# The order of row stores and loads at the start of an attention stage

## What was changed

In the first steps of the attention, SyncE's order of issue is another. `put_rows` of half-group 1 moves from behind the loads of group 2 to ahead of group 1's load of v and of all loads of group 2, and `put_rows` of half-group 2 from behind the loads of group 3 to ahead of them. Everything else is the same.

```diff
         lead.load_ones(sp, 1)
         lead.load_qk(sp, 0, 1)
         store_rest(sp)
+        lead.put_rows(sp, 0, 1)
         lead.load_v(sp, 0, 1)
         lead.load_ones(sp, 2)
         lead.load_ones(sp, 3)
         lead.load_qk(sp, 0, 2)
         lead.load_v(sp, 0, 2)
-        lead.put_rows(sp, 0, 1)
+        lead.put_rows(sp, 0, 2)
         lead.load_qk(sp, 0, 3)
         lead.load_v(sp, 0, 3)
-        lead.put_rows(sp, 0, 2)
```

## What the kernel has to compute

```python
qh = proj(layernorm(x), w_q, b_q); kh = proj(ctx, w_k, b_k); vh = proj(ctx, w_v, b_v)
scores = jnp.einsum('bhsd,bhtd->bhst', qh, kh) / np.sqrt(32)
attn = jax.nn.softmax(scores, axis=-1)
out = jnp.einsum('bhst,bhtd->bhsd', attn, vh)
```

## Baseline

| what | value |
|---|---|
| median of 3 runs | 1903.71 us (1901.38 to 1904.84) |
| profiled execution | 1900.85 us, span 1899.1 us |
| PE busy | 1850.7 us, 97% |
| DVE busy | 1449.6 us, 76% |
| POOL busy | 1079.7 us, 57% |
| ACT busy | 1071.6 us, 56% |
| chain that ended last | PE 89%, DMA 3%, POOL 2% |
| PE's waits for the rows | 13.5 us, once |

### One profiled run, no edit

One profiled execution on the slowest core, in us unless ns is written; L12 is line 12 of the kernel. 1 busy time (PEld: TensorE's weight loads), 2 busy tenths in 40 slices (PEclk: granted clock), 3 DMA queues, 4 the chain that ended last, 5 costly groups with the idle time before them and its releaser, 6 DMA issues.

```text
span 1899.1 us, 26596 instructions
## 1 busy us (share of the span) xinstructions
PE 1850.7 (97%) x9314; PEld 1234.7 (65%) x9314; DVE 1449.6 (76%) x2510; ACT 1071.6 (56%) x1895; POOL 1079.7 (57%) x429
## 2 busy tenths in 40 slices
PE   7999997999999999999999999999999999999997
PEld 6888885455555555555555544777888888888886
DVE  6455765788888788888888866767797888888976
ACT  4222223566666666666666675656655755655654
POOL 1000003799999999989989885774333433333332
PEclk9999999999999999999999999999999999999999
DMA  7658549323344444433334213993011110210110
GB/s 271 229 213 244 210 159 220 79 63 66 65 83 90 90 90 84 90 72 67 66 72 90 101 60 109 321 332 107 23 45 47 43 44 22 67 44 22 45 45 24
DMA packets 120693, 200.08 MB, mean 105 GB/s; under 512 B 11126, under 2 KB 43894, under 8 KB 120054
## 3 DMA queue, kind: packets, MB, share of 16 engines
q1 hardware_dynamic: 120572, 198.58, 36.4%
HBM read 122.43 MB, written 75.50 MB: 104 GB/s over the span
## 4 chain that ended last, share of the span: by engine, by line
PE 89%; DMA 3%; POOL 2%; ACT 1%; SPq 1%; DVE 1%; issue 1%; DVEq 0%; POOLq 0%
PE att_sm L230 14%; PE prj_pj L599 13%; PE att_st L908 12%; PE att_o L922 12%; PE att_st L1766 9%; PE att_sm L1766 9%; PE att_den L935 4%; PE att_den L1786 3%; PE att_sm L1786 3%; PE att_st L1786 3%; PE att_o L1786 3%; DMA mrg_xt<-in_x 2%; ACT att_probs L832 1%; POOL mrg_xt L1158 1%; PE prj_tp L613 1%
## 5 line engine op out<-in xcount | busy, mean ns | idle before, releaser
L237 DVE TENSOR_REDUCE att_mx<-att_sm 128x1 f32<-128x512 f32 x1024 | 627.0, 683 | 159.1 <-PE att_sm L230 159.1
L832 ACT ACTIVATE att_probs<-att_st 128x512 f32<-128x512 f32 x1024 | 523.0, 606 | 277.5 <-PE att_st L908 274.1
L796 POOL TENSOR_TENSOR att_psum<-att_probs 128x2048 f32<-128x2048 f32 x94 | 430.4, 4578 | 131.8 <-ACT att_probs L832 131.8
L230 PE MATMUL att_sm<-att_ks,att_qs 96*128 96x512 f32 x1024 | 431.8, 423 | 14.5 <-DMA att_qs<-att_m_rows 13.5
L1623 POOL TENSOR_TENSOR ffn_a<-ffn_a,ffn_v 128x512 f32<-128x512 f32 x128 | 219.0, 1711 | 371.0 <-DVE ffn_v L1636 371.0
L908 PE MATMUL att_st<-att_qs,att_ks 98*128 98x512 f32 x1024 | 392.1, 405 | 4.3 <-ACT att_probs L832 3.8
L230 PEld LDWEIGHTS att_sm<-att_ks,att_qs 96*128 96x128 f32 x1024 | 193.3, 189 | 196.3 <-issue 88.0
L792 POOL TENSOR_TENSOR att_psum<-att_psum,att_probs 128x2048 f32<-128x2048 f32 x62 | 285.1, 4598 | 9.3 <-POOL att_psum L792 0.5
L922 PE MATMUL att_o<-att_probs,att_vg 128*32 128x512 f32 x2048 | 245.4, 597 | 0.0
L908 PEld LDWEIGHTS att_st<-att_qs,att_ks 98*128 98x128 f32 x1024 | 191.5, 190 | 77.7 <-ACT att_probs L832 35.7
L1572 ACT ACTIVATE ffn_g<-ffn_v,mrg_lower_bias 128x512 f32<-128x512 f32 x128 | 92.8, 725 | 226.0 <-DVE ffn_v L1636 223.1
(11 more groups left out here) (173 smaller groups left out, 3231.9 us busy)
## 6 DMA issues: line engine op xcount, KB each, us to landing
att_qs<-q_hi SPq DMA_DIRECT2D x64, 256.0 KB, 10.1
att_ks<-k_hi SPq DMA_DIRECT2D x32, 512.0 KB, 10.5
prj_xt<-in_x SPq DMA_DIRECT2D x8, 1024.0 KB, 11.7
k_hi<-prj_kh SPq DMA_DIRECT2D x8, 1024.0 KB, 5.0
k_lo<-prj_kl SPq DMA_DIRECT2D x8, 1024.0 KB, 7.7
v<-prj_vt SPq DMA_DIRECT2D x8, 1024.0 KB, 4.4
att_qs<-q_lo SPq DMA_DIRECT2D x32, 256.0 KB, 8.7
att_ks<-k_lo SPq DMA_DIRECT2D x16, 512.0 KB, 14.1
```

What stands on the lines that cost most here:

```text
L230: nc.tensor.matmul(self.sm_ps[i % RING][:], self.qs[g][0:STACK, half, j, st * P:(st + 1) * P], self.ks[g][0:STACK, j, th * NT:(th + 1) * N ...
L237: nc.vector.tensor_reduce(self.mx2[h % 2][:, i // SB, i % SB:i % SB + 1], self.sm_ps[i % RING][:], AX_X, ALU.max).then_inc(self.sm_read, 1)
L796: nc.gpsimd.tensor_tensor(total[:], probs[:, e % PS], probs[:, e % PS + 1], ALU.add).then_inc(sum_done, 1)
L832: nc.scalar.activation(probs[:, s % PS, j], st_ps[(GH * s + j) % SCORES % RING][:], ACT.Exp, scale=SCALE).then_inc(exp_done, 1)
```

## Forecast, written ahead of the run

The prediction took TensorE as the bound where the change acts, except for one wait. Removing that wait (13.5 us) and the half clock after it (about 2 us) summed to 15.5 us, giving 1888.2 us, range 1886 to 1895.

## On the chip

The kernel now needs 0.71% less time.

The kernel after took 1889.72 us (median of 4 runs, 1889.47 to 1890.27), the kernel before 1903.9 us. The ratio is 0.9929 with a 95% interval of 0.9917 to 0.9942: 14.2 us less. Run again beside another set of runs of before it took 1888.14 us against 1903.64 us, ratio 0.9916 (0.99 to 0.9933). The profiled execution took 1889.92 us, with a span of 1888.1 us.

A forecast was written before the change was run, and what follows sets the result against it.

The forecast's parts named there:

- The wait, 13.5 us: TensorE after step 7, 323.1 to 336.58 us: its 13.50 us wait for the second half-group's rows of maxima goes.
- When the rows would be there: Second half-group's rows: last transfer leaves near 319.2 us, landed at about 321.5 us, 1.6 us before TensorE asks.
- The half clock after the pause, about 2 us: TensorE, 336.58 to 341.01 us: ten matmuls 0.43 us apart return to the 0.23 us pace, about 2 us gained.
- Nothing else should take it back: Rest of the attention: TensorE waits for nothing else there, so the 15.5 us shift reaches the end.
- The way to a slower time: Held-back loads of groups 2 and 3 delay next rows or maxima: new wait plus half clock, 1919 us; slower 0.02.
- an empty queue: Third half-group's rows turn near 343 us, after group 2's loads end near 339 us, with group 3's loads behind them.

## Afterwards

### Why the prediction was right

**The cause.** The kernel is faster because TensorE's one pause in the attention, 13.50 us, is gone. The attention goes by groups of heads, each in two half-groups of queries, and TensorE had waited for four 4 KB transfers of the second half-group's row maxima, which were issued behind about 4 MB of loads that nothing needed yet. They landed 20.1 us after VectorE had transposed them; issued ahead of those loads they land 4.3 us after it, and TensorE asks 6.5 us after it. This was tested by amounts: with all 4 MB ahead and the next loads no longer close behind, the wait was 11.17 us and the time 1901.78 us; with 2.6 MB ahead, 4.90 us and 1895.85 us; with 0.6 MB ahead, none and 1890.04 us.

**The wait, 13.5 us: right.** The prediction put it down to SyncE coming late and the bytes ahead; both were at work. SyncE reached the rows 0.5 us after they were ready, a small part; the issue crawl and the landing made up the rest. With the rows issued from ScalarE's empty queue the issue was quick and the last transfer took 15.13 us to land, for 1901.07 us in all; it landed 17.8 us after the transpose, against 17.7 us from SyncE's queue with the same loads ahead. So it is the shared DMA engines that were full, and the blocked issue cost nothing of its own. One cause the prediction left out: 2.3 of the 20.1 us came from the loads issued behind the rows, and were gone when these were held back. It also took 326.26 us for the moment at which the last transfer had left; that is the end of the third one's issue, and the fourth's ran from 326.30 to 328.62 us, inside the 10.24 us.

**When the rows would be there: right within 0.7 us.** Forecast were 5 us from the transpose to the landing and 1.6 us to spare; measured were 4.3 us and 2.2 us.

**The half clock after the pause, about 2 us: right in kind, a little large.** Ten matmuls at 0.43 us instead of 0.23 us were to cost 2 us. From the end of the pause to the last transpose the kernel gained 1.6 us. Before, the granted clock stood at 0.50 (1.2 GHz) for 13.65 us from 327.3 us, after TensorE had gone idle at 323.1 us; after, it stays at 1.00 (2.4 GHz) there. The Trainium skill (page "TensorE: Matmul & The Clock Gate", section "What's actually happening") says that the throttled clock is the default and activity releases it; at this pause the trace agrees.

**"Nothing else should take it back": the step that failed.** The sum was 15.5 us, and the prediction let all of it reach the end. Of the 15.2 us that the profile shows up to the last transpose of maxima, 1.7 us are given back behind it: at the attention's tail, 4 us after that transpose, the granted clock is 0.50 for 3.4 us, sixteen matmuls take 3.53 us instead of 1.92, and the stretch up to the merge takes 43.3 us instead of 41.6. The three profiled executions without a wait for rows all have this fall, the five with one have none there. That leaves 13.5 us from the attention's start to the merge, in both profiles of the kernel after. The medians gave 14.2 us and 15.5 us; runs of before spread over 7 us, more than the difference of those numbers, so that the second equals the forecast sum is luck. Why the clock falls there, and only in the kernels without a pause, is open. It is not TensorE's own work at that place: its matmuls from 2 us before the transpose to the fall start at the same moments, within 0.03 us, in all eight executions. Whether the moment at which the tail is reached decides it, or something else that the pause changed, none of the runs isolates.

**The way to a slower time: a real danger, which the second move averts.** The prediction feared that the held-back loads of groups 2 and 3 would delay the next rows, as a second wait on top of the old one, for 1919 us. In the kernel after they do not, because group 3's loads are held back behind those rows. With only the second half-group's rows moved, and the third's left behind group 3's loads, the loads of groups 2 and 3 went out in one go, the third half-group's rows waited behind them, TensorE stood for 14.43 us at the next half-group, and the kernel took 1905.57 us: one wait in place of the other, and no gain at all. The prediction counted on an empty queue for those rows without saying that the second move is what empties it. Before the change that move had little to do: the third half-group's rows were ready only at 358.3 us, 22 us after the last of group 3's loads had been issued, and the DMA engines had been idle since about 350 us. On its own it brought 2 us (1901.78 us), as the loads behind the second half-group's rows no longer slowed their landing.

### What to carry to other kernels

A small transfer on the critical path pays for the bulk loads that are in flight when it is issued: have the issuing engine put it out first, and hold back loads that are wanted much later, even if the queue then stands idle, as SyncE's did here for 7.5 us. Look at the next transfer of the same kind too, because removing a pause takes away the time in which the backlog had drained, and the wait can reappear whole one stage on. Moving the small transfer to another engine's queue is no substitute: with group 3's loads held back in both, it took 1901.07 us from ScalarE's queue and 1901.78 us from SyncE's, a difference within the noise, and it cost ScalarE 3.2 us of issue.

### What the runs showed of the hardware

- Issue can block: with 4 MB issued in the 7.6 us before, SyncE's next issue took 7.26 to 7.36 us, and behind the loads of two groups 12.05 us, where a free one takes 0.61 to 0.65 us. With 2.6 MB issued in the 7.4 us before it took 0.65 us, and the landing alone was late (9.40 us). Some 1.5 MB had been moved by then in the first and the third case (an estimate: 7.5 us at 200 GB/s), so about 2.6 MB and 1.1 MB were left.
- Two queues share the delay: 4 KB from ScalarE's otherwise empty queue landed 15.13 us after its issue began, while SyncE's loads ran. On quiet DMA engines the last of the four landed 2.3 us after its issue began (321.69 to 323.97 us).
- Loads issued after a transfer slow it too: 10.24 us to land with 3.5 MB following, the first of it issued 2.4 us behind, and 7.93 us without.
- The clock fell to half at the attention's tail, at 1123.2 us in the kernel after, without a pause ahead of it. The window from 1110 to 1120 us there has TensorE busy for 9.79 us (columns: us, busy time and instructions of PE, PEld, DVE, ACT and POOL, the granted clock, the DMA share and GB/s):

```profile
1110.00:1120.00 10.00, 9.79 (x60) 4.27 (x59) 8.37 (x19) 6.16 (x13) 9.71 (x3) 1.00 0.00 0
```

From 1120.7 to 1123.1 us, just before the fall, its matmuls came 0.49 us apart, half the pace of the 0.23 us elsewhere, after a wait of 0.23 us for ScalarE's exponentials. The executions in which the clock did not fall have the same spacing at the same place.
